# Two products of constants ahead of each wait for rows in an expert stage, and a new order of steps

## The edit

In `turn`, for pairs 4 to 25, two bf16 matmuls of a block of ones by itself (512 columns each, the block read four times over) are issued into the bank that has just been taken, ahead of the wait for the loaded rows. The transposes then overwrite the bank, so nothing of the output depends on them. ORDER is replaced by another string with the same steps in another sequence, from its first line on; its lines are cut here to two.

```diff
+KEPT_BUSY = (4, 26)
...
         x = xs[t % LOADS]
         i, bank = grab(late, f"turn.{t}")
+        if KEPT_BUSY[0] <= t < KEPT_BUSY[1]:
+            for _ in range(2):
+                pe.matmul(bank[:, :], ones_bf[:, :], spread(ones_bf[:, :].unsqueeze(1), 1, 4), start=True, stop=True)
         pe.wait_ge(s_row[t % LOADS], moved(t))
         for j in range(tiles_of(t)):
             for k in range(KH):
...
 ORDER = (
-    "p0p0p0p0p0p1p0p0p0p0s0p1p1p1p0p1p1p1p0p1l0p1p1l0l0p3p1s0l0s0l0l0p1p2l0l0s1s1s0s0l0s1l1l0s0p2p2p2r0p2p2p2p2r0r0l1p2p2l1r0"
...
-    "x0lfrereececlfecrex0x0eeedw0edsfsfx0lfx0eeedx0eclfx0y0eex0eeecx0eclfx0x0x0x0x0ecx0x0x0x0ecx0x0x0rfeex0x0x0edrfedx0rfx0ed"
...
+    "p0p0p0p0p0p0p1p0p0p0p2p3p1p1p1p1p0p1s0p1p1l0s0p1l0l0l0s0l0l0s0p1s0p0p1s1p1l0l0l0s1l1l0s0s1p2p2p2r0p2l1p2s1l1p2r0p2l1r0p2"
...
+    "lfedsflfreecsfx0reedecx0x0ecececececrfececw0x0rew0edeerfrfx0x0eex0x0x0x0x0x0x0x0x0x0x0x0x0x0x0x0x0x0x0x0x0x0edeex0x0ee"
...
```

More of the change, by code:

```diff
@@ L1310 @@
 ORDER = (
-    "p0p0p0p0p0p1p0p0p0p0s0p1p1p1p0p1p1p1p0p1l0p1p1l0l0p3p1s0l0s0l0l0p1p2l0l0s1s1s0s0l0s1l1l0s0p2p2p2r0p2p2p2p2r0r0l1p2p2l1r0"
-    "p2l1s1s1l1s0e0s1e0l1s2s1l1e0l1l1s2l2r0s2s2e0l1p3p3p3p3p3e0p3p3p3p3p3r1l2r0e0r1l2s2l2p4s3r1e0l2s2e0p3l2p5s3p4s3p4p4l2e0l2"
-    "l2e0p4l2p4p4p4r1p4l3s2r2p4p4e0l3s3l3e0s3e1p6l3e1r1e0l3s4s3r2s4l3r2l3s4e1l3l3l4e1p5s3p5s4p5s4e0p5p5l3p5p5r1r2s4l4l4p5p5p5"
-    "l4r3e2r2p5e1l4r3e2l4s5s5l4l4s5e1r3p6e2p6p6l4e2p6r3p6l4p6p6e0l5p7e1s4s5p6p6l5e1r4l5l5e2s6r3e1l5r2r4e1l5l5e3s5r4p7e2s6s6p7"
@@ L1315 @@
[L1315 to L1322, removed]
@@ L1323 @@
-    "x0lfrereececlfecrex0x0eeedw0edsfsfx0lfx0eeedx0eclfx0y0eex0eeecx0eclfx0x0x0x0x0ecx0x0x0x0ecx0x0x0rfeex0x0x0edrfedx0rfx0ed"
-    "ededrfedededx0edx0efx0efx0x0x0x0eex0efefx0x0x0x0x0x0x0x0x0eex0x0x0x0x0x0efeem0x0x0x0x0x0eex0m0eex0x0x0efx0eex0m0m0x0x0ee"
-    "eex0x0efx0x0x0eex0x0x0m0efeex0x0efm0efefx0efefx0efx0m0x0x0x0x0x0x0x0z0x0z0x0efx0x0x0x0x0x0x0x0x0x0x0x0x0x0x0x0x0z0z0z0z0"
-    "z0x0z0x0x0x0x0x0x0x0x0x0x0x0x0x0x0x0x0x0x0x0x0x0x0x0x0x0x0x0x0x0x0x0x0x0x0x0x0x0x0x0x0x0x0x0x0x0x0x0x0x0x0x0x0x0x0x0x0x0"
+    "p0p0p0p0p0p0p1p0p0p0p2p3p1p1p1p1p0p1s0p1p1l0s0p1l0l0l0s0l0l0s0p1s0p0p1s1p1l0l0l0s1l1l0s0s1p2p2p2r0p2l1p2s1l1p2r0p2l1r0p2"
@@ new lines @@
+    "l1r0s0p2s1s2s2l1l1l1e0p3p3p3s2p3s1l1l1p3p3p3p2s1p3p4r1p3e0p3s2l2s2l2l2l2r0p3r1l2s3s3l2p6p4p4p4l2r1l2e0l2p4p4p4p4l3l2p5s3"
+    "r0e0s2r1e0p4l3s3e1l3l3p4r1s3r2e0l3e1l3p4e1s2e1p5p5p5r2l3p5r2p5p5p5e0p5e0l3l3l3r2e0l4e0p5p5l4e2s3p5e0l4s4r1e1r3l4e1e0r2l4"
+    "e2s4l4e0s4p6l4s3p6s4s5l4p6p8e2l4s4p6l5r3p7p6p6r3p6l4e1p6e2e1e1e0s4e0l5p6p6e1l5s5r2l5e2s4r3r4e3s5l5l5pae3e1s5r3s5p7l5e2e3"
+    "e1l5p7e1p7l5p7p7l5p7l6p7e3e2r4p7e1e2e2e2r4s5e1p7p7e3s6l6s6r4l6e2s5l6e4e2e4r4l6p7l6l6l6e2s6s6r3r5e3l6e4p8p8p8s6e2p8l6p9p8"
@@ new lines @@
+    "p8p8e4e3r4s6l7p8r5e2pbr5p8e3l7s7s7l7e3l7e3e3r6e4s7r5l7e5l7e3l7e5l7r5p8s6e4s7l7e3p9p9e5p9s7p9p9l7l8p9e5r6p9e4r6p9e4e3e4e4"
+    "s7p9p9e3r6l8e5s8r7l8s7r6r5l8e6p9s8e6l8e4s8l8pae4l8l8e4e5s9s8pal8e6l9l8r7pae6s8e4r7e4papapapae5s8l9pae5papar7r6l9s9e5l9e5"
+    "e6e5e5l9l9e7r7s8l9s9s9e7l9sae6r8l9e7e5pbpbpbl9s9s9e5pdpbpbpbe7pblae6pbr8e5r8pce6lapbe6pbr7lalar8lapblae6sae7r9lae6e8s9sa"
+    "e8e6r8e7pclapcsalae6e8pcsasae6pcpcpcpclbe7r8pclae8r9r9e7e6pcsbe7e7lbralbsbr9lbe9lbe8e8lbsbe7sbsbr9salbe7e9pdpdpdralbsce9"
@@ new lines @@
+    "ralbe9pde7pdpdpdpde8rae8lbpclcpesbpde7e8pde7e8lclce9rbsceae8lcralcpdr9lce8scpfscsce9pee8pelceasbearbpescrbe8pepepeeasdpe"
+    "e9pee9lclclde8pee9lde9lde9rcrbe9easdldrasdseebsdrbldpeebrcldeae9sdseldrcldpfpfebsepflde9sdebe9pfeapfrdleeaeapfpfw0eaeaea"
+    "ealerclerbeaebecrdpfleeceaebsepfrdselfecpfleleecebpflfleeblesfebebebebebseeblflerdeby0lfy0y0lfsfecresfedlfy0sfy0y0ecedlf"
+    "lfedsflfreecsfx0reedecx0x0ecececececrfececw0x0rew0edeerfrfx0x0eex0x0x0x0x0x0x0x0x0x0x0x0x0x0x0x0x0x0x0x0x0x0x0edeex0x0ee"
@@ L1327 @@
+    "x0x0x0x0rfx0edx0x0x0x0x0x0x0edx0x0edx0ededx0x0x0x0eex0y0efx0efx0x0x0x0ededx0x0eex0x0efedefx0x0m0edx0x0m0x0eeeex0x0efx0x0"
+    "x0eeeeeex0x0x0eex0x0efeex0eeeex0x0x0x0efx0m0m0m0m0x0efefefefefm0x0efx0efefx0x0x0x0x0x0x0z0x0z0x0x0x0x0x0x0x0x0x0z0x0x0z0"
+    "z0x0x0z0z0z0x0x0x0x0x0x0x0x0x0x0x0x0x0x0x0x0x0x0x0x0x0x0x0x0x0x0x0x0x0x0x0x0x0x0x0x0x0x0x0x0x0x0x0x0x0x0x0x0x0x0x0x0x0x0"
     "x0x0x0x0x0x0x0x0x0x0x0x0x0x0x0x0x0x0x0x0x0"
```

## The computation

```python
x = layernorm(x + attn(x, ...))              # chunks of 128 tokens, in order within a sequence
scores = einsum('bsh,eh->bse', x, gate_w)
chosen = argmax(scores, axis=-1)             # one expert of 8 for each token
y = x + expert_w[chosen] @ x                 # 256x256 per expert
x = layernorm(x + y)
```

## The kernel as it stood

| | us |
|---|---|
| median of 3 runs | 548.45 (547.86 to 552.41) |
| the profiled execution's own time | 541.91 |
| its span in the profile | 540.7 |
| TensorE (PE) busy in the span | 445.8 (82%) |
| VectorE (DVE) busy | 381.2 (71%) |
| GpSimd (POOL) busy | 326.1 (60%) |
| ScalarE (ACT) busy | 308.8 (57%) |

### Profiler output for the unedited kernel

The page is one execution under the profiler, slowest core; times in us unless marked ns, Lnnn a source line. Parts: engine busy times, 40 slices in busy tenths (PEclk is TensorE's granted clock), DMA queues, the critical chain, the costliest instruction groups (busy, mean ns, idle before and its releaser), DMA issues.

```text
span 540.7 us, 11149 instructions
## 1 busy us (share of the span) xinstructions
PE 445.8 (82%) x3502; PEld 339.0 (63%) x3502; DVE 381.2 (71%) x1123; ACT 308.8 (57%) x779; POOL 326.1 (60%) x451
## 2 busy tenths in 40 slices
PE   4589898999988899998899899887569769677890
PEld 2356665877856576766678686655447558466780
DVE  3465976889969788686969788687677447536561
ACT  2254465576486658456673767466438567445662
POOL 2005345275683966768585847676716777767777
PEclk9797999999999999799899899999689779979997
DMA  9422444344545263554536363557364647547631
GB/s 243 139 71 67 119 71 139 99 88 129 149 106 151 73 197 75 161 113 129 134 100 152 88 166 84 169 139 213 124 141 101 185 139 212 164 160 230 210 126 60
DMA packets 61354, 73.21 MB, mean 135 GB/s; under 512 B 17293, under 2 KB 48206, under 8 KB 61296
## 3 DMA queue, kind: packets, MB, share of 16 engines
q1 hardware_dynamic: 50624, 46.12, 30.9%
q0 software_dynamic: 8848, 25.44, 17.8%
q10 hardware_dynamic: 1824, 0.93, 0.6%
HBM read 44.19 MB, written 19.22 MB: 117 GB/s over the span
## 4 chain that ended last, share of the span: by engine, by line
PE 26%; DVE 26%; POOL 16%; ACT 12%; issue 10%; DMA 8%; SPq 1%; ACTq 0%; POOLq 0%; DVEq 0%
DVE kq_in L559 9%; POOL sorted_rows L1033 6%; PE bank L518 6%; PE bank L1248 3%; DMA y<-in_hidden 3%; ACT rows L966 3%; ACT os L1282 3%; POOL out L1287 3%; DMA out<-os,xs_token 3%; PE bank L536 3%; PE bank L605 3%; POOL rstd L958 2%; DVE gt L609 2%; DVE grad_w L815 2%; PE bank L920 2%
## 5 line engine op out<-in xcount | busy, mean ns | idle before, releaser
L1033 POOL DMA_INDIRECT sorted_rows<-rows,index x64 | 68.9, 1076 | 30.0 <-issue 14.2
L1287 POOL DMA_INDIRECT out<-os,xs_token x71 | 70.2, 988 | 21.7 <-issue 13.8
L559 DVE SCALAR_TENSOR_TENSOR kq_in<-shared,conv_w,kq_in 128x256 f32<-128x256 f32 x144 | 70.6, 548 | 7.3 <-ACT kq_in L553 7.1
L518 PE MATMUL bank<-front 128*64 128x256 f32 x512 | 61.4, 395 | 7.1 <-DMA bias_t<-in_bias_t 7.1
L605 PE MATMUL bank<-front 128*128 128x256 f32 x256 | 63.0, 395 | 4.8 <-DVE bias_g L324 4.8
L1248 PE MATMUL bank<-shared,front 128*128 x212 | 55.3, 407 | 6.9 <-ACT rs L1267 3.9
L605 PEld LDWEIGHTS bank<-front 128*128 128x128 f32 x256 | 48.5, 197 | 12.8 <-issue 6.6
L518 PEld LDWEIGHTS bank<-front 128*64 128x64 f32 x512 | 36.6, 142 | 26.8 <-DMA bias_t<-in_bias_t 7.1
L1248 PEld LDWEIGHTS bank<-shared,front 128*128 128x128 f32 x212 | 40.7, 203 | 14.4 <-issue 9.4
L937 DVE SCALAR_TENSOR_TENSOR y<-bank,rms,gt 128x256 f32<-128x256 f32 x64 | 26.5, 477 | 26.6 <-ACT rows L967 13.6
L966 ACT ACTIVATE rows<-y,rstd 128x256 f32<-128x256 f32 x64 | 33.2, 591 | 18.3 <-POOL rstd L960 15.9
(11 more groups left out here) (212 smaller groups left out, 1198.4 us busy)
## 6 DMA issues: line engine op xcount, KB each, us to landing
front<-sorted_rows SPq DMA_DIRECT2D x71, 130.0 KB, 2.4
front<-in_hidden_t SPq DMA_DIRECT2D x16, 512.0 KB, 4.7
decay<-gate_clear SPq DMA_DIRECT2D x16, 512.0 KB, 4.0
y<-in_hidden POOLq DMA_DIRECT2D x16, 512.0 KB, 6.3
q<-kq_in SPq DMA_DIRECT2D x64, 64.0 KB, 2.1
carry<-carry_rows SPq DMA_DIRECT2D x32, 128.0 KB, 2.8
hq<-hq SPq DMA_DIRECT2D x64, 64.0 KB
shared<-in_w_expert SPq DMA_DIRECT2D x2, 1024.0 KB, 8.5
```

Source lines behind the costliest of these rows:

```text
L518: ins = pe.matmul(halves[half(side), kind, :, :], w[:, k, kind * D:(kind + 1) * D], pairs[:, k, side, :, :], start=k == 0, stop=k == KH - 1)
L559: dve.scalar_tensor_tensor(dst, raw[g][:, kind, :, tap:tap + P], conv_w[:, kind, tap:tap + 1], dst, ALU.mult, ALU.add))
L1033: pool.indirect_dma_start(sorted_rows[:, :], bass.IndirectOffsetOnAxis(index[i2][:, b:b + 1], 0), R[:, b, :], None, bounds_check=NE * REGI ...
L1287: pool.indirect_dma_start(out[:, :], bass.IndirectOffsetOnAxis(xs_token[t % LOADS][:, i:i + 1], 0), os_[o][:, i, :], None, bounds_check=TO ...
```

## Expected

TensorE was taken to bound the kernel up to 400 us, with a shifting limit in the expert stage. Order 0, exposed products 4 to 6 us, clock giving back 6 to 8: about 3 us less, 545 us, between 534 and 556.

## Timing with the edit

Slower: a run takes 0.81% more time than it did.

The changed kernel took 551.64 us (median of 26 runs, 543.05 to 556.97) beside 547.16 us for the kernel before in runs on the same chips: a ratio of 1.0081, with a 95% interval of 1.0044 to 1.0117. It is slower by 0.8%. The forecast was 545 us, slightly faster; the time lies within the range that was given, on the other side of no change.

What follows compares the result with a forecast made beforehand.

Steps and rivals of the forecast that it cites:

- A new order adds or removes no work, so 0 with some 6 us either way.: Up to 400 us, TensorE busy 28.01 of 30 us: a new order trades only two idle microseconds, 0 ± some 6 us.
- Each added product costs 0.22 to 0.3 us of TensorE, 10 to 13 us in all.: Expert stage: the 44 added products take 10 to 13 us of TensorE, at 0.22 to 0.3 us each.
- The upper price of 0.5 us: Expert stage: upper estimate for one added product, scaled up from four bf16 products of 32 columns in 0.27 us.
- A third to a half is exposed, 4 to 6 us.: Expert stage: products mostly fill TensorE's idle time or push back epilogue and next pair; 4 to 6 us lengthens the kernel.
- the way to a slower kernel that the prediction named: Expert stage: TensorE's queue limits the pairs and the clock still falls in epilogue waits; products fully exposed, 557 us.
- The clock could give back 6 to 8 us.: Expert stage: about 20 us at the lower clock, TensorE some 60% busy, could give back 6 to 8 us.

## Afterwards

### Why the prediction was wrong

**The main cause.** The kernel became slower because the new order of steps makes TensorE wait in the first 125 us, and TensorE then works at the lower clock. Three waits, of 3.3, 1.8 and 3.2 us, are new; the longest before was 1.7 us. In the first and the third the order puts taps of another unit's convolution on VectorE (3.07 and 4.95 us) ahead of a 0.4 us operation of the learn stage for which TensorE's queue is already waiting; in the second six taps and several other operations stand ahead of it on VectorE, and ScalarE, which loads an activation table first (1.28 us), delivers its input no earlier. After each the granted clock falls, to 0.57, 0.58 and 0.70 in the next few microseconds: from 60 to 125 us it is 0.84 in place of 1.00, and from 90 to 104 us TensorE works without a pause at 0.57, close to the lower of its two levels (1.2 of 2.4 GHz), while the other engines wait for it. The sixth unit's projection starts at 124.7 us in place of 109.3. With the new order alone, without a single added product, the kernel took 551.65 us (1.0146 times before, 1.0093 to 1.0200); with five waits of that start, these three among them, filled by products of constants it took 537.41 us (0.9821, 0.9725 to 0.9917), and with four steps brought forward so that these three waits go or shrink 537.04 us (0.9799, 0.9683 to 0.9915).

**Waits or clock.** Filling the waits did not shorten them, since the work behind them still needs VectorE's result; it only kept the clock at 1.00. That brought the projection from 124.0 us, with the order alone, to 115.6; with the old order and the products it starts at 110.6. So some 8 of the 13 us by which the new order alone is late there are the clock's price, and not the waits' own. The Trainium skill, page "TensorE: Matmul & The Clock Gate", section "What's actually happening", says that the default state is throttled and that activity releases it. The traces agree in part: the clock is 1.00 where the waits are filled, but without the filling TensorE was busy for 14.00 us of 14 at a mean of 0.57, and no run here shows why activity did not release it sooner.

**"A new order adds or removes no work, so 0 with some 6 us either way."** This step failed. The prediction took a busy share of 28 us in 30 from one stretch in the middle and read it as a bound for the whole first layer: only the two idle microseconds could be traded. From 0 to 390 us of the kernel before TensorE was in fact busy for 335.6 us, so 54 were idle. And work on TensorE has no fixed length: behind the second new wait the 32 products of the fifth unit's projection took 5.30 us in place of 3.67. In the first 125 us there was clock to lose, since before it stood at 1.00 from 60 us on. The size was off as well: with the first 224 of the 981 steps in the new order and the rest in the old one the kernel took 565.16 us (1.0379, 1.0327 to 1.0431), and with the old start and the new rest, products included, 535.82 us (0.9809, 0.9757 to 0.9861). The new start alone costs 3.8%, the new rest alone gives about 1.9%, and the measured 0.8% is what is left of a loss and a gain, though the two shares do not simply add up. That the time lies within the stated range is owed to this cancelling and not to the reasoning. In marks of the traces: the start is 13.4 us later at the sixth projection (124.0 us with the order alone, 110.6 with the products in the old order), the rest of the new order gains 7.6 us up to the first transposes of the expert stage (395.7 us with the old start, 403.3 with the old order), which leaves 5.8; the medians of the changed kernel and of the one before differ by 4.5.

**"Each added product costs 0.22 to 0.3 us of TensorE, 10 to 13 us in all."** Right in size, at the lower end: two take 0.43 us, so 44 take 9.5 us. In the old order TensorE's busy time in the expert stage grew by 5.9 us with them. (The upper price of 0.5 us, which the forecast did not use, does not follow from its row: 128 columns in 0.27 us scale up to 1.1 us for 512.)

**"A third to a half is exposed, 4 to 6 us."** Too much. With the products in the old order the kernel took 544.51 us, 0.9979 times before (0.9941 to 1.0017), and the expert stage is 139.7 us long in place of 138.8. TensorE was idle for 36 of the 138.8 us there, and the products went into that time. So the way to a slower kernel that the prediction named, products exposed in full and 557 us, did not come about.

**"The clock could give back 6 to 8 us."** This failed too. With the products in the old order the granted clock in the expert stage rose from 0.88 to 0.90 only, and the stage did not become shorter. Two products fill 0.43 us of a wait. In the changed kernel the stretches at the lower clock come after a wait of 3.1 us for the epilogue, which the products do not fill (0.52 from 460 to 470 us), and after the one long wait for loaded rows, of 6.1 us, which they fill only at its start (0.50 from 505 to 510 us). In the start of the new order 44 such products, put ahead of the waits in numbers that filled them, brought some 14 us by the medians. (The middles of the terms, 5 us of cost against 7 us of gain, add up to 2 us less and not to the 3 that the prediction states.)

**What stays open.** Whether the products are worth anything in the new order is not shown: the ratios are 1.0081 with them and 1.0146 without, with intervals that overlap, the medians are equal (551.64 and 551.65 us), and in the traces the expert stage is 138.8 us long with them and 136.9 without, at a clock of 0.91 in both. Filling the waits moved the sixth projection by 8.4 us and the medians by 14.2, or 3.2% by the ratios to the kernel before. The profiled executions of those two kernels also differ by 8.4 us, but they are the slowest of six for the filled kernel and the fastest of six for the order alone; where the rest of the medians' difference comes from is not located. Which later part of the new order brings its gain was not tried: with the old start and the new rest the granted clock from 125 to 390 us is 0.99, where the old order with the products has 0.96, but no run separates that from the order itself.

### What to carry to other kernels

Before a new order of steps is put down as neutral, follow the small operations that the busiest engine waits for and see what the order puts ahead of them on the other engines' queues, table loads included; here four steps decided. Price a new wait on TensorE with the work that follows it at the lower clock as well as with its own length, and put filler products where the trace shows long waits and in numbers that fill them, not one pair wherever a wait stands in the code. A change of two parts is measured part by part, since a sum near zero can hide a loss and a gain of 2 to 4%.

### What the runs showed of the hardware that was not expected

In the changed kernel the granted clock fell behind a wait of 1.8 us and one of 0.5 us, with TensorE busy 2.18 of 4 us; it then stayed down while TensorE worked without a pause (14.00 us busy of 14, mean clock 0.57). Products of constants, whose results nobody reads, put into the waits of that start, held it at 1.00 from 60 to 125 us. A pair of the same products (0.43 us) ahead of a 6.1 us wait did not: the clock was 0.50 behind it.
